# A selective scan with its state rows turned from channels to (state, batch) pairs, and blocks of 40 steps instead of 20

## What was changed

The state now has the 128 pairs (state n, sequence b) on the partitions and the 256 channels along the free dimension, still in rows of 11 elements, so the scan has the same shape. B and C thus become one value for each partition and step (`bcs`). dt x is made by GpSimd, turned by TensorE, written to DRAM and read back once for each n (`dtx_rep`), and VectorE multiplies it with B from there. The decays are made as tanh in the old layout, 320 elements an instruction (`th`), turned by 20 TensorE transposes a segment, and ScalarE's exp reads the turned tanh from PSUM. The sum over n is a matmul over partitions with C spread into a selecting matrix (`cpad`, by GpSimd): one matmul of 256 columns for each step, into three groups of output partitions. The norm is squared by ScalarE with its accumulator, summed by TensorE, clamped by VectorE, and GpSimd makes the factor and the carry. A block has 40 steps, so 26 blocks are run; each projection has twice the columns. The normalised input of the layer goes through DRAM and comes back block by block. In the loop `s` is the segment of the block.

```diff
-BLK = 2 * SEG
+BLK = 4 * SEG
...
+        dt = sb("dt", [P, 2, K, B, BLK])
+        dtx = sb("dtx", [P, 2, K, B, SEG])
+        dtxT = sb("dtxT", [TOK, 2, K * P])
+        dtx_rep = sb("dtx_rep", [P, 2, SEG, K * P])
+        bcs = sb("bcs", [P, RING, 2, BLK])
+        th = sb("th", [P, 2, K, NS, B, BLK])
+        decay = sb("decay", [P, 2, K * P, 1 + SEG])
+        state = sb("state", [P, 2, K * P, 1 + SEG])
+        cpad = sb("cpad", [P, 2, SEG, 32])
...
+    PAIR = 2
+    NP = SEG // PAIR
+    PARTS = [(0, 4), (4, SEG)]
+    NU = len(PARTS)
...
+            def dtx_to_dram(blk, s):
+                if not there(blk, s):
+                    return
+                if not isinstance(blk, int) or blk * SEGS + s >= 2:
+                    sp.wait_ge(dtx_in[s % 2], blk * 32 + 16 * (s // 2))
+                    sp.sem_inc(passed, 1)
+                dtxT_ready.wait(sp, blk, s + 1)
+                sp.dma_start(dtx_rows[s % 2].rearrange("b t d -> (b t) d"), dtxT[:, s % 2]).then_inc(dtx_out[s % 2], 16)
...
+            def dtx_to_rows(blk, s):
+                if not there(blk, s):
+                    return
+                sp.wait_ge(dtx_out[s % 2], blk * 32 + 16 * (s // 2) + 16)
+                sp.sem_inc(passed, 1)
+                u_ready.wait(sp, blk, (s - 1) * NU)
+                sp.dma_start(dtx_rep[:, s % 2].rearrange("p t d -> p (t d)"),
+                             dtx_rows[s % 2].rearrange("b t d -> b (t d)").unsqueeze(0).to_broadcast([NS, B, SEG * K * P])
+                             ).then_inc(dtx_in[s % 2], 16)
...
+            def times_x(blk, j, s):
+                if not there(blk, s):
+                    return
+                if s == 0:
+                    dt_ready.wait(pool, blk, 1)
+                    xc_ready.wait(pool, blk, K)
+                t_dtx.wait(pool, blk, s - 1)
+                to, at = dtx[:, s % 2], s * SEG
+                ins = pool.tensor_tensor(to, dt[:, j % 2, :, :, at:at + SEG], xc[:, j, :, :, 1 + at:1 + at + SEG], ALU.mult)
+                if isinstance(blk, int) and blk == 0 and s == 0:
+                    ins.then_inc(pool_own, 1)
+                    pool.wait_ge(pool_own, 2)
+                    ins = pool.memset(to[:, :, :, 0:PAD], 0.0)
+                dtx_ready.mark(ins)
...
+            def spots(blk, j, s):
+                if not there(blk, s):
+                    return
+                if s == 0:
+                    pool.wait_ge(spread_in[j], (blk - j) * 4 + 16)
+                mm_y.wait(pool, blk, s - 1)
+                cpad_ready.mark(pool.tensor_tensor(cpad[:, s % 2], spot[:], wide(bcs[:, j, 1, s * SEG:(s + 1) * SEG], 2, [P, SEG, 32]), ALU.mult))
...
+            def factor(blk, s):
+                if not there(blk, s + 1):
+                    return
+                over_ready.wait(pool, blk, s + 1)
+                carried.wait(pool, blk, s)
+                fac_ready.mark(pool.tensor_tensor(fac[:], over[:], minus_half[:], ALU.pow))
+                fac_ready.wait(pool, blk, s + 1)
+                mm_y.wait(pool, blk, s)
+                carried.mark(pool.tensor_tensor(state[:, (s + 1) % 2, :, 0], state[:, s % 2, :, SEG],
+                                                fac[:, 0:1].to_broadcast([P, K * P]), ALU.mult))
...
+            def tanhs(blk, k, lo, hi):
+                if not block_there(blk):
+                    return
+                for n in range(lo, hi):
+                    if n == 0:
+                        dt_ready.wait(act, blk, 1)
+                        t_tanh.wait(act, blk - 1, 0)
+                    q, m = divmod(n, NS)
+                    ins = act.activation(th[:, k, q, m], dt[:, k, q], ACT.Tanh, scale=a_scale[:, q, m:m + 1])
+                if hi == K * NS:
+                    th_ready.mark(ins)
...
+            def exps(blk, s):
+                if not there(blk, s):
+                    return
+                scanned.wait(act, blk, s - 1)
+                for p in range(NP):
+                    t_tanh.wait(act, blk, s * NP + p + 1)
+                    exp_read.mark(act.activation(decay[:, s % 2, :, 1 + PAIR * p:1 + PAIR * (p + 1)].rearrange("p d t -> p t d"),
+                                                 tan_bank[(s + p) % 2][:].rearrange("p (t d) -> p t d", t=PAIR), ACT.Exp, scale=16.0))
...
+            def square(blk, s):
+                if not there(blk, s + 1):
+                    return
+                scanned.wait(act, blk, s + 1)
+                sq_ready.mark(act.activation(squares[:], state[:, s % 2, :, SEG], ACT.Square, scale=1.0 / 20.0, accum_out=ssq[:, 0:1]))
...
+            def step(blk, j):
+                for s in range(SEGS):
+                    nxt, at = (s + 1) // SEGS, 8 * ((s + 1) % SEGS)
+                    def some(lo, hi):
+                        tanhs(blk + 1 + nxt, (j + 1 + nxt) % 2, at + lo, at + hi)
+                    exps(blk + nxt, (s + 1) % SEGS)
+                    if s == 2:
+                        softplus(blk + 2)
+                        for q in range(K):
+                            x_in(blk + 3, (j + 3) % RING, q)
+                        gate_in(blk + 3, (j + 3) % RING, 0)
+                        clamp_tanh(blk + 2, j % 2)
+                    some(0, 3)
+                    if s == 0:
+                        bc_in(blk + 2)
+                    dtx_rows_in(blk, s + 3)
+                    out(blk, s - 3)
+                    if s == 2:
+                        gate_in(blk + 3, (j + 3) % RING, 1)
+                    some(3, 6)
+                    square(blk, s)
+                    some(6, 8)
...
+            def decays_in(blk, k, s):
+                if not there(blk, s):
+                    return
+                th_ready.wait(pe, blk, 1)
+                for p in range(NP):
+                    exp_read.wait(pe, blk, s * NP + p - 1)
+                    to = tan_bank[(s + p) % 2][:].rearrange("p (t q d) -> p t q d", t=PAIR, q=K)
+                    for t in range(PAIR):
+                        for q in range(K):
+                            ins = pe.transpose(to[:, t, q], th[:, k, q, :, :, s * SEG + PAIR * p + t].rearrange("p n b -> p (n b)"), ident[:])
+                    t_tanh.mark(ins)
...
+            def turn_dtx(blk, s):
+                if not there(blk, s):
+                    return
+                dtx_ready.wait(pe, blk, s + 1)
+                dtxT_ready.wait(pe, blk, s)
+                for q in range(K):
+                    ins = pe.transpose(dtxT_ps[:, q * P:(q + 1) * P], dtx[:, s % 2, q].rearrange("p b t -> p (b t)"), ident[:])
+                t_dtx.mark(ins)
...
+            def outputs(blk, s):
+                if not there(blk, s):
+                    return
+                scanned.wait(pe, blk, s + 1)
+                cpad_ready.wait(pe, blk, s + 1)
+                yrow_ready.wait(pe, blk, s)
+                for i in range(4):
+                    for g in range(3):
+                        t = 4 * g + i
+                        if t < SEG:
+                            m = 32 if g < 2 else 16
+                            ins = pe.matmul(y_dtx[32 * g:32 * g + m, 0:K * P], cpad[:, s % 2, t, 0:m], state[:, s % 2, :, t],
+                                            start=(i == 0), stop=(i == (3 if g < 2 else 1)))
+                mm_y.mark(ins)
...
+            def step(blk, j):
+                for s in range(SEGS):
+                    nxt, prev = (s + 1) // SEGS, -1 if s == 0 else 0
+                    decays_in(blk + nxt, (j + nxt) % 2, (s + 1) % SEGS)
+                    if s == 0:
+                        for m in range(K):
+                            project_dt(blk + 2, (j + 2) % RING, m)
+                    elif s == 2:
+                        project_gate(blk + 3, (j + 3) % 2, 0)
+                    outputs(blk, s - 1)
+                    if s == 0:
+                        project_bc(blk + 2, (j + 2) % RING)
+                    turn_dtx(blk, s + 3)
+                    late = -1 if s < 2 else 0
+                    turn_y(blk + late, (j + late) % RING, (s - 2) % SEGS)
+                    project_out(blk, s - 3)
+                    if s == 1:
+                        for q in range(K):
+                            project_x(blk + 3, (j + 3) % 2, q)
+                    elif s == 2:
+                        project_gate(blk + 3, (j + 3) % 2, 1)
+                    norms(blk, s)
...
+            def inputs(blk, j, s, part):
+                if not there(blk, s):
+                    return
+                if part == 0:
+                    if s == 0:
+                        take_b(blk, j)
+                    dve.wait_ge(dtx_in[s % 2], blk * 32 + 16 * (s // 2) + 16)
+                    mm_y.wait(dve, blk, s - 1)
+                lo, hi = PARTS[part]
+                at = s * SEG
+                u_ready.mark(dve.tensor_tensor(state[:, s % 2, :, 1 + lo:1 + hi].rearrange("p d t -> p t d"), dtx_rep[:, s % 2, lo:hi],
```

(164 more changed lines are left out.)

576 lines of the change are left out of this document (265 added, 311 removed).

## The program it belongs to

```python
xc = conv(x_branch) + conv_b;  xc = xc * sigmoid(xc)
dt = soft_clamp(softplus(xc @ W_dt.T + b_dt), 0.001, 0.1, 0.5)     # a tanh
Bp, Cp = xc @ W_B.T, xc @ W_C.T
dA = exp(soft_clamp(dt[..., None] * A, -8.0, 8.0, 0.5))            # a tanh and an exp for each (b, t, d, n)
dB = dt[..., None] * Bp[:, :, None, :]
def step(h, inp):                                                  # 1024 steps, h is [8, 256, 16]
    h = h * dA_t + dB_t * x_t[:, :, None]
    nrm = sqrt(sum(h * h, axis=(1, 2)))
    fac = minimum(20.0 / (nrm + 1e-8), 1.0)
    h = where(t % 10 == 0, h * fac, h)
    y = einsum('bdn,bn->bd', h, C_t) + D_param * x_t
out = (y * gate * sigmoid(gate)) @ W_out.T
```

## Where the time went without the edit

| what | before |
|---|---|
| median of 3 runs | 5749.88 us (5749.13 to 5767.27) |
| span of the profiled execution | 5737.1 us |
| busy over the span: PE, DVE, ACT, POOL | 74%, 72%, 49%, 38% |
| from 3800 to 4200 us, inside the block stage: PE, DVE, ACT, POOL | 298, 380, 255, 192 us of 400 |
| the VectorE scan | 104 times, 6025 ns each |
| largest DMA group | `rep` from DRAM, 52 times 2560 KB |

### Profiler output for the unedited kernel

How to read it: one execution, slowest core, us unless ns; L and a number is a source line. 1 busy time by engine, 2 the same in 40 slices (tenths; PEclk the granted TensorE clock), 3 DMA queues, 4 the chain that set the end, 5 groups by cost and what they waited for, 6 DMA issues and landing times. The chain is left out here.

```text
span 5737.1 us, 83736 instructions
## 1 busy us (share of the span) xinstructions
PE 4240.0 (74%) x27706; PEld 3360.8 (59%) x27706; DVE 4150.7 (72%) x7570; ACT 2807.1 (49%) x5996; POOL 2173.8 (38%) x1370
## 2 busy tenths in 40 slices
PE   7888847777777777787777437777777777774587
PEld 4554535555555665565555337776777777774355
DVE  4555466666565666667666559999999999995688
ACT  4444434444444444454444255666666666660122
POOL 2433443333333333333333124444444444442233
PEclk9898878899899998899988767788888787885788
DMA  0000010000000000000000122222222222222200
GB/s 21 7 15 15 4 47 3 10 3 11 3 11 3 4 9 3 10 3 10 3 6 3 39 90 77 76 76 76 76 76 76 76 78 75 76 95 73 69 22 22
DMA packets 170114, 207.98 MB, mean 36 GB/s; under 512 B 50783, under 2 KB 161738, under 8 KB 163083
## 3 DMA queue, kind: packets, MB, share of 16 engines
q1 hardware_dynamic: 169867, 204.61, 10.9%
HBM read 174.10 MB, written 26.30 MB: 35 GB/s over the span
## 5 line engine op out<-in xcount | busy, mean ns | idle before, releaser
L1808 PE MATMUL c_bank<-c_state,c_ident 128*128 128x80 f32 x6528 | 834.3, 290 | 0.0
L1808 PEld LDWEIGHTS c_bank<-c_state,c_ident 128*128 128x128 f32 x6528 | 817.1, 207 | 18.6 <-issue 18.6
L1928 DVE TENSOR_TENSOR_SCAN c_state<-c_decay,c_state 128x2816 f32<-128x2816 f32 x104 | 626.6, 6025 | 21.6 <-ACT c_decay L1713 5.9
L1659 POOL TENSOR_TENSOR c_state<-c_state,c_rep 128x1280 f32<-128x1280 f32 x208 | 625.1, 3025 | 6.8 <-DVE c_state L1928 6.8
L1655 POOL TENSOR_TENSOR c_norm<-c_ssum,c_half_pow 128x8 f32<-128x8 f32 x103 | 238.7, 2317 | 1018.5 <-DVE c_ssum L1922 1018.5
L1707 ACT ACTIVATE c_decay<-c_dt,c_a_scale 128x160 f32<-128x160 f32 x1664 | 538.2, 421 | 5.2
L976 PE MATMUL b_bank<-b_w_qkv,b_hT 128*128 x768 | 438.6, 721 | 38.4 <-issue 24.6
L837 POOL TENSOR_TENSOR b_rstd<-b_var,b_minus_half 128x4 f32<-128x4 f32 x32 | 32.2, 1006 | 1070.1 <-DVE b_var L1136 1070.1
L911 ACT ACTIVATE b_probs<-b_shifted_s 128x512 f32<-128x512 f32 x256 | 161.3, 630 | 548.4 <-DVE b_shifted_s L1226 548.4
L1916 DVE TENSOR_TENSOR c_state<-c_rep,c_dtx 128x1280 f32<-128x1280 f32 x208 | 410.6, 2016 | 10.4 <-DVE c_dtx L1902 7.9
L966 PE MATMUL b_bank<-b_ident,b_rot 128*128 128x128 f32 x1024 | 167.0, 316 | 285.5 <-DVE b_rot L1200 285.5
(11 more groups left out here) (336 smaller groups left out, 10983.2 us busy)
## 6 DMA issues: line engine op xcount, KB each, us to landing
c_rep<-scan_spread SPq DMA_DIRECT2D x52, 2560.0 KB, 8.8
c_xt<-after_attention SPq DMA_DIRECT2D x16, 512.0 KB, 4.1
scan_out<-c_rows SPq DMA_DIRECT2D x104, 40.0 KB
a_xt<-in_x SPq DMA_DIRECT2D x8, 512.0 KB, 4.8
after_mamba<-a_yo SPq DMA_DIRECT2D x8, 512.0 KB, 3.5
b_xt<-after_mamba SPq DMA_DIRECT2D x8, 512.0 KB, 5.4
after_attention<-b_last_rows SPq DMA_DIRECT2D x8, 512.0 KB, 3.5
scan_rows<-c_xn SPq DMA_DIRECT2D x8, 512.0 KB, 3.9
```

Of the source, the lines that this page charges most:

```text
L1659: ins = pool.tensor_tensor(h, h, rep[:, k, 1, :, seg], ALU.mult)
L1808: pe.matmul(to, ident[:], s6[:, q, n, :, 0:SEG], start=(n == 0), stop=False)
L1928: scan_ready.mark(dve.tensor_tensor_scan(h, decay[:, k, seg].rearrange("p r t -> p (r t)"), h, 0.0, ALU.mult, ALU.add))
```

## Forecast, written ahead of the run

The slowest engine of each segment was taken to bound the kernel: 16.0 us on average, 14.0 with side-by-side outputs. Taking 14.6, 104 times 2.65 saves 276 us, less some 20 for the start: 5490 us, range 5290 to 5640.

## Timing with the edit

New time over old: 0.970, so faster.

The median went from 5750.45 us to 5579.59 us (5572.46 to 5588.24, 4 runs): 0.970 times the time before, 95% interval 0.9676 to 0.9725. That is 171 us less, where 260 were forecast.

The account below looks back on a forecast made before the run.

Parts of the forecast that it names:

- VectorE sets the pace of the kernel before: Block stage: VectorE sets the pace before the change, 17.25 us a segment; after it VectorE needs some 11.4 us.
- Held up beside GpSimd: VectorE's first factor instruction in a segment, 2.3 us, was said to be held up beside GpSimd.
- most of the norm and carry would be hidden behind the product: Norm and carry pass through four engines behind VectorE's product; most of that was expected hidden, no size given.
- ScalarE's exps of 512 elements take 0.6 us: Estimate of 0.6 us for one exp on ScalarE, within about 8.9 us of ScalarE work a segment.
- 20 transposes cost 3.4 us: TensorE's transposes in a segment: 3.4 us of its 12.1, by about 36 ns plus 1.04 a column for one instruction.
- ten output matmuls cost 6.1 us: TensorE's output matmuls in a segment: 6.1 us of its 12.1, by the same price for one instruction.
- The way to a slower kernel: State read at a stride of 11 elements costs TensorE 1.6 times as much: 18.7 us a segment, 5920 us; slower, chance 0.10.
- the slowest engine gives the time of a segment: Block stage: slowest engine by segment gives 16.6, 18, 17.2 and 12.1 us, average 16.0; 14.0 with output groups side by side.
- the forecast of 14.6: Segment time in us taken for the block stage, where the sums gave 16.0, or 14.0 with output groups side by side.
- the case of serial outputs: The three output groups do not run side by side on TensorE: outputs 6.1 us, a segment 16.0 us on average.
- a longer start costs about 20 us: A longer start takes some 20 us off the 276 us saved over 104 segments.

## Afterwards

### Why the prediction was right in direction and range, and where its sums were off

The kernel became faster by 3.0%, 171 us. The main cause: in the kernel before, VectorE set the pace, and a quarter of that pace (4.5 of 17.3 us a segment) was time lost beside GpSimd's product of the states with C. With that product left out and nothing else changed, the kernel before took 5247.8 instead of 5747.5 us: the two factor instructions fell from 2.30 and 1.28 to 0.17 us each and the product with B from 2.11 to 1.49, 4.5 us a segment. The change does the product with C on TensorE and takes the factor off VectorE, and VectorE's share of a stretch inside the block stage fell from 380 to 301 us of 400.

Most of that did not arrive. A segment went from 17.3 to 16.2 us, not to the 12.7 of that run, since ScalarE and TensorE now wait for each other in a ring that passes through every segment: the square of the norm on ScalarE, the norm matmul, twenty transposes that alternate with five exps, the outputs, two copies on ScalarE, three tanhs, and the square again. Four changes to the kernel after show it, which itself stands at 0.970 of the kernel before. With the three tanhs moved only in ScalarE's order, out of the way of the square, the kernel took 5474.0 us, 0.954 of the kernel before on the same chip. With a third bank between transposes and exps it took 5498.7, 0.959. With the exps written side by side it took 5458.2, 0.949. With 1.8 us added to the outputs by their order it took 5690.5, 0.990. And the rival, that the scan's own chain of norm, clamp, power and carry sets the cycle, is out: with VectorE's product moved ahead of the clamp, GpSimd's power fell from 3.0 to 0.54 us and the time stayed at 5585.2, 0.971.

The clock goes round with this ring. Where TensorE had stood 2.4 to 5.5 us for the square, three segments of four, the clock granted over the following transposes was 0.51 to 0.54 and the twenty took 5.7 us; where it had stood 0.1 us, 0.99 and 4.4 us. With the tanhs moved, two of these waits fell to about 1.0 us, and the transposes behind them took 5.0 and 4.5 us at 0.83 and 0.85. What the clock alone costs was not isolated.

Point by point:

- That VectorE sets the pace of the kernel before: right. "Held up beside GpSimd" was said of the first factor instruction alone, 2.3 us; the third and the product were held up too, 4.5 us in all. The prediction underrated what the old product cost, and this had no part in its sum. The Trainium skill (SBUF — State Buffer, Who interferes with whom) says that a VectorE instruction with two SBUF inputs contends with a GpSimd instruction that reads SBUF, that one in a two-port mode, which a `tensor_scalar` can enter, contends with GpSimd, and that whichever issues first has the shared ports for its whole length. The trace agrees: 2.11 against 1.49 us for the product and 2.30 against 0.17 for the factor, and after the change 3.0 us for the power beside the product and 0.54 without it.
- That most of the norm and carry would be hidden behind the product: wrong in size. VectorE stood 62 of 345 us for the norm, 3 us a segment. This wait is a mark of the ring, not of the carry: shortening the power by 2.5 us left the time as it was.
- That ScalarE's exps of 512 elements take 0.6 us: mis-sized. They took 1.10 us, because they write 11 elements apart; side by side they took 0.60. This was estimated from an exp that wrote nearly side by side.
- That 20 transposes cost 3.4 us: about right at the full clock, 3.5 us with a third bank to run ahead into. But at the lower clock, in three segments of four, they took 4.5 us even so, and paced by the exps 5.7 (4.4 at the full clock). The sum had one price for each instruction and no term for the clock.
- That ten output matmuls cost 6.1 us, or less if the groups run side by side: they do, 3.8 us, and 5.6 when issued group by group. The way to a slower kernel, a stride of 11 elements that makes them 1.6 times as long (9.7 us), did not happen: even group by group they stayed under 6.1. The Trainium skill (TensorEngine Tiling (Array Packing), Key Properties) says that different tiles can execute matmuls in parallel; the trace agrees, by a factor of about 1.5 here.
- That the slowest engine gives the time of a segment, 16.0 us on average or 14.0 with the output groups side by side: this is the step that failed. The groups did run side by side, and the segment took 16.2. The rule takes it that engines overlap; here each waits in its own order for the other. The fullest engine, TensorE, was busy for 308 of 400 us, which is some 12.5 of those 16.2. That the forecast of 14.6 came as close as it did is luck: it leaned from 14.0 towards the case of serial outputs, whose 6.1 us did not happen.
- That a longer start costs about 20 us: 31.6 us. Against that stand some 32 us at the end, where the last three intervals fell from 20.6, 23.0 and 26.0 to 12.4 us each, which was not foreseen.

What stays open: how much of the 500 us could be kept. The run without the product with C does no such product at all, so 12.7 us a segment is no target for a kernel that does it elsewhere. And how long the ring would be with TensorE at its full clock throughout.

### What to carry to other kernels

Where work moves to engines with room, add up the loop and not only the loads: follow one result through the order of each engine until it comes back to the same instruction, and count every instruction that stands ahead of it in a queue. Two engines that are busy for some 75% of the time and hand each other small pieces can be full, and the cheapest repair is order: independent work belongs where an engine waits, not ahead of the result that others need (here, moving three tanhs was worth some 92 us). Read the granted clock of a stretch before you call a piece of TensorE's work slow: the same twenty transposes took 4.4 or 5.7 us, and a wait had come before the longer ones.

### What the runs showed of the hardware that was not expected

- ScalarE writing 512 float32 values at a stride of 11 elements took 1.10 us, and 0.60 us side by side.
- A power of one column on GpSimd took 0.54 us alone and 3.0 us when VectorE's product of two SBUF operands had started just before it.
- Three groups of output partitions: 3.8 us for 20 instructions of 256 columns issued in turn, 5.6 us group by group, both at a granted clock of 0.99 to 1.00.
- A transpose of 128 x 128 float32 whose source steps by 160 bytes took 113 ns at a granted clock of 1.00 and 214 ns at 0.50 (medians from start to start in unbroken rows). The attention stage's transposes of the same size took 109 and 213 ns in the same execution, so the step cost next to nothing and the clock nearly a factor of two.
- Behind waits of TensorE of 2.4 to 5.5 us the granted clock was 0.51 to 0.54, behind 0.1 us 0.99, behind about 1.0 us, in the kernel with the tanhs moved, 0.83 and 0.85.
